# Two layers of attention and experts on one core: ScalarE instead of VectorE copies layer 1's transposed maxima, a slot later for three groups of four; the first item's routing moves back, and TensorE gets more filler products

## The chip, the cores and the metric

The kernel runs on one core of one Trainium2 chip. The metric is the device time of one execution in microseconds (us). Five engines work side by side, each on its own queue of instructions, and wait for each other only through semaphores: TensorE (PE) multiplies and transposes, VectorE (DVE), ScalarE (ACT) and GpSimd (POOL) do the work on elements, SyncE (SP) issues every DMA.

## The reference, cut to what matters

Eight items of 512 tokens with 128 channels go through two layers. Each layer normalizes its input, and adds an attention and an expert block to it.

```python
x = L0_attn_x                                        # (8, 512, 128)
xn = _layernorm(x)
x = x + _L0_attn_ref(xn, ...) + _L0_ffn_ref(xn, ...)  # 16 heads of 64, windows of 64 tokens + 16 kept keys; 8 experts
xn = _layernorm(x)
x = x + _L1_attn_ref(xn, ...) + _L1_ffn_ref(xn, ...)  # 16 heads of 8, causal over 512 tokens; 8 experts
```

The change touches two parts of this. In layer 0's experts the weights of a token come from a routing function:

```python
w = exp(-dist / 0.1) * in_zone
fb_w = exp(-dist / 0.3) * one_hot(top2)   # used where no expert is in the zone
fb_w = fb_w / clip(fb_w.sum(-1), 1e-08)
w = where(no_expert, fb_w, w)
return w / clip(w.sum(-1), 1e-08)
```

In layer 1's attention the softmax takes the maximum of each row off its scores:

```python
att = einsum('bhtd,bhsd->bhts', q, k) * scale
att = softmax(where(causal_mask, -inf, att))
```

## The kernel before, in words

Each engine has one program, written out by hand in `build`. It runs over the items `b`, and within one over layer 0 (two halves `a` of 8 heads) and layer 1. Some of the next item's layer 0 is put into the present item's layer 1. TensorE's results go to seven PSUM banks (an eighth gathers sums). `claims()` lists in program order which job takes a bank and which semaphore count frees it; `bank_plan()` gives each job the bank that was claimed longest ago, and `claim` makes TensorE wait for that bank's last reader.

Layer 1's attention is a loop over 69 slots, which TensorE, ScalarE, GpSimd and VectorE each write out in the same order. The 16 heads are four groups `g` of four, each with 11 rough jobs and 11 score jobs:

- `rough_job(slot)`, slots 0 to 43: raw scores of 11 slots a group (L912, L915, L918), which VectorE reads once for their row maxima (`reduce_max`, L1610).
- At the last slot of a group (`maxima_slot(g)` = 10, 21, 32, 43) VectorE splits the maxima into two bf16 parts in three steps (L1616 to L1618, semaphore `max1_parts`).
- `MAX_TURN` = 1 slot later (11, 22, 33, 44) TensorE transposes them into the bank `("maxT1", g)` (`turn`, L567, reads `mpx1`), and VectorE copies the 8 rows out to `mT1` (L1623, which the profile calls `glc`, since they lie in that tensor's space). SyncE's `rows_group(g)` stores them (L528, `mrows`), and loads them as two more rows of `QS` (L530). A bank or a row that is waited for late holds TensorE.
- `scores_job(slot - 19)`: the scores again, now with the maxima taken off by those two rows (L930, from slot 19; group `g` begins at slot 19 + 11 g, so 19, 30, 41, 52). ScalarE takes the exponential of each (L1166), GpSimd masks it (L1243), and three slots behind the score TensorE multiplies with the values (L946).
- Beside these stand the last experts of layer 1 (slots 5, 11, 14), and of the next item: the transposition of its maxima (slot 15, read by VectorE at 16, L1327), of its tokens (slot 22), its routing product `z` (slot 32; read by VectorE at 33, L1345, which frees its bank for the rough job of slot 35), and its routing steps on VectorE from slot 51 on. The transposed output of two groups (`o1`) is turned back at slot 45.

The first item has no earlier item to hide in, so its layer 0 starts in the open: DMA of weights, `queries`, `rough0`, the maxima, `values0`, the scores (L781 puts the maxima in, L790 multiplies), then on VectorE the routing (`route_distance` to `route_scale`, L1352 to L1394), `moments0` of item 1 (L1253, L1256), and the trimming of the last quarter of the probabilities (L1504, `probs_cut`), for which the row sums on TensorE (L818) wait.

`unread_products(o, n)` (L581) writes n products of 128 columns into a bank before its real job; nobody reads them. They fill time in which TensorE would wait: 30 before the weights are folded, 24 before the first query, 30 before the first transposed maxima, and in the last item 30 before layer 1's tokens are transposed, 24 before the first rough job, and 12, 16 and 12 at the end.

Of the kernel before, what the change touches and what calls it, by code (L numbers as in the profile page):

```python
# [10 lines left out]
BF16 = mybir.dt.bfloat16  # L11
F16 = mybir.dt.float16
ALU = mybir.AluOpType
ACT = mybir.ActivationFunctionType
# [4 lines left out]
S = 512  # L19
# [9 lines left out]
GH = 4  # L29
# [79 lines left out]
def maxima_slot(g):  # L109

    return NMJ * g + NMJ - 1


# [10 lines left out]
def claims():  # L124
# [42 lines left out]
    for b in range(BATCH):  # L167
# [53 lines left out]
        for slot in range(SLOTS):  # L221
            if slot < N1:
                add(b, ("rough1", slot), "max1", slot + 1)
            if 0 <= slot - S_LAG < N1:
                add(b, ("scores1", slot - S_LAG), "probs1_made", slot - S_LAG + 1)
            if 0 <= slot - V_LAG < N1 and (slot - V_LAG) % (2 * NEJ) == TILE_ENDS[0]:
                add(b, ("pv1", (slot - V_LAG) // (2 * NEJ)), "pv1_copied", (slot - V_LAG) // (2 * NEJ) + 1)
            if slot in EXPERT_AT:
                add(b, ("hidden", EXPERT_AT[slot]), "gelu_made", EXPERT_AT[slot] + 1)
            if slot == TURN_MAX and more:  # L230
                add(b + 1, ("maxT", 0), "maxT_copied", 1)
            if slot == TURN_X and more:
                add(b + 1, "xT", "xT_copied", 1)
            if slot == TURN_Z and more:
                add(b + 1, "z", "route0", 1)
            if slot == PM_AT and more:
                add(b + 1, ("pm_scores", 0), "pm_probs", 1)
            if slot == values_slot(NG - 1) and more:
                v_jobs(b + 1, 0, range(1))
            for g in range(NG):  # L240
                if slot == maxima_slot(g) + MAX_TURN:
                    add(b, ("maxT1", g), "maxT1_copied", g + 1)
                if g % 2 and slot == turn_slot(g):
                    add(b, ("o1", g // 2), "o1_ready", g + 1)
# [31 lines left out]
def build(nc, ins, out):  # L276
    plan = PLAN
    with ExitStack() as ctx:
# [20 lines left out]
        def bank(b, job):  # L299
            return banks[:, plan[b, job][0], :]  # L300
# [253 lines left out]
        def _(pe):  # L554
# [124 lines left out]
            pe.wait_ge(s_const, 2)  # L679
            unread_products(bank(0, "xT"), 30)  # L680
            pe.wait_ge(loads["fold"], 32)
# [18 lines left out]
            pe.wait_ge(s_clear, CLEARED)  # L700
            turn_maxima0(first, claim_first, 0, 30)
            pe.wait_ge(s_split, 1)
# [3 lines left out]
            for b in range(BATCH):  # L706
# [146 lines left out]
                if not more:  # L853
                    unread_products(o, 30)
                turn(o, lambda t: xn1[:, t, :], lambda t: pe.wait_ge(sem["xn1_ready"], up("xn1_ready", t + 1)))\
# [6 lines left out]
                if more:  # L862
                    queries(up_next, claim_next, 0, range(Q_SECOND, Q_THIRD))
                o = claim("z1")
                pe.wait_ge(sem["x1T_copied"], up("x1T_copied", 1))
                for t in range(NT):
# [84 lines left out]
                for slot in range(SLOTS):  # L951
# [20 lines left out]
                    for g in range(NG):  # L972
                        if slot == maxima_slot(g) + MAX_TURN:
                            turn(claim(("maxT1", g)), lambda t: mpx1[:, 2 * GH * t:2 * GH * t + P],
# [18 lines left out]
        def _(scalar):  # L993
# [67 lines left out]
            for b in range(BATCH):  # L1061
# [89 lines left out]
                for slot in range(SLOTS):  # L1151
# [7 lines left out]
                    if 0 <= m < N1:  # L1159
                        i, h0, k, w = EXP_JOBS[m % NEJ]  # L1160
                        scalar.wait_ge(sem["scores1_made"], up("scores1_made", m + 1))
                        if m >= RING:
# [3 lines left out]
                        scalar.activation(ring[:, m % RING, 0:w * k], bank(b, ("scores1", m))[:, 0:w * k], ACT.Exp)\  # L1166
                            .then_inc(sem["probs1_made"], 1)
                    if slot == PM_AT + 1 and more:
                        pm_probs(b + 1, 0)
# [78 lines left out]
        def _(dve):  # L1248
# [207 lines left out]
            route_nearest(up_first, 1)  # L1456
            route_fallback(up_first)
            route_choose(up_first)
            route_scale(up_first)
            dve.wait_ge(loads["keep"], 16)  # L1460
            for b in range(BATCH):
# [33 lines left out]

                if more:
                    moments0(up_next)
                if b:
                    add_output(upto(b - 1))
                for a in range(2):  # L1500
# [11 lines left out]
                    for w in range(2):  # L1512
                        dve.reciprocal(rd[:, SEG * w:SEG * (w + 1)], bank(b, ("den", a, w))[:, 0:SEG]).then_inc(sem["rden_made"], 1)
                    weighted(4 * a)
                    if a == 0:
                        queries16(up, 1, range(HH))
                        maxima0(b, 1)
                    if a and b == 0:
                        remainder("w1", w1, 4)
# [86 lines left out]
                for slot in range(SLOTS):  # L1606
# [5 lines left out]
                    for g in range(NG):  # L1612
                        if slot == maxima_slot(g):
# [4 lines left out]
                            step(up, "max1_parts", dve.tensor_copy(mp1[:, :, 1, :], mx1[:, 1, :, :]))  # L1618
                        if slot == maxima_slot(g) + MAX_TURN:
                            dve.wait_ge(sem["maxT1_made"], up("maxT1_made", g + 1))  # L1620
                            if g >= 2:
                                dve.wait_ge(sem[f"max1_stored{g % 2}"], up(f"max1_stored{g % 2}", 16 * (g // 2)))
                            dve.tensor_copy(mT1[:, g % 2, :], bank(b, ("maxT1", g)).bitcast(BF16)[0:2 * GH, 0:S]).then_inc(sem["maxT1_copied"], 1)  # L1623
                        if g % 2 and slot == turn_slot(g) + 1:
# [109 lines left out]
```

## Time and profile before

| | us |
|---|---|
| runs, median (lowest to highest) of 3 | 1144.82 (1143.27 to 1150.44) |
| the profiled execution | 1142.81 |
| its span, first to last instruction | 1140.8 |
| TensorE, VectorE, ScalarE, GpSimd busy | 1072.9, 798.9, 561.3, 243.3 |
| mean granted clock of TensorE | 0.991 |

The profile is of one execution. The span leaves 2.0 us of that execution out, before the first and behind the last instruction. An item takes some 137 us and looks the same for items 1 to 6; numbers below are mostly read from item 1, whose slots begin at 265 us. In a row of the timeline a count (x4) merges neighbours of one form, and the time in brackets is the idle time of the engine ahead of it, with what ended it; PE's weight loads (PEld) are rows of their own. Granted clock 1.00 is 2.4 GHz, 0.50 is 1.2 GHz.

### The profile page before, as it was taken

The numbers are of one execution on the slowest core, as the hardware profiler recorded it, in microseconds if no ns is written. First come the engines' busy times: TensorE is split into PE (matmuls) and PEld (weight loads), VectorE is DVE, ScalarE is ACT, GpSimd is POOL, SyncE is SP. The second block draws the span as 40 slices with busy tenths as digits, with TensorE's granted clock in tenths as the row PEclk, the third lists the DMA queues.
The fourth block names the chain that finished last, engine by engine and source line by source line (L and its number), as shares of the span: only waits on it lengthen the run. The fifth ranks groups of instructions, "written<-read, shape, count | busy, mean of one in ns | idle before, by whom it ended". The sixth has DMA issues, their size and how long they took to land.

```text
span 1140.8 us, 34742 instructions
## 1 busy us (share of the span) xinstructions
PE 1072.9 (94%) x14634; PEld 776.2 (68%) x14690; DVE 798.9 (70%) x1987; ACT 561.3 (49%) x1033; POOL 243.3 (21%) x535
## 2 busy tenths in 40 slices
PE   7799999999999999999999999999989999999887
PEld 6578747777477864778557774677746777477763
DVE  7768776577766785766867678667776677765673
ACT  5434465264643547335563455634466264643235
POOL 3211043110422014120240203411043110412013
PEclk8899999999999999999999999999999999999899
DMA  8000310003100220003010040100400003000120
GB/s 300 21 4 8 94 27 21 4 27 75 25 22 4 75 40 12 22 3 98 18 30 4 2 98 18 31 3 3 99 27 20 4 24 77 17 21 5 67 47 11
DMA packets 34814, 43.01 MB, mean 38 GB/s; under 512 B 3706, under 2 KB 29314, under 8 KB 34626
## 3 DMA queue, kind: packets, MB, share of 16 engines
q1 hardware_dynamic: 34660, 40.79, 13.1%
q8 instruction: 117, 1.92, 0.7%
q14 instruction: 37, 0.30, 0.1%
HBM read 25.57 MB, written 15.20 MB: 36 GB/s over the span
## 4 chain that ended last, share of the span: by engine, by line
PE 75%; DVE 14%; issue 4%; POOL 3%; ACT 3%; DMA 1%; POOLq 0%; DVEq 0%; ACTq 0%
PE banks L574 10%; DVE mx L1610 9%; PE banks L558 8%; PE banks L559 7%; PE banks L560 7%; PE banks L946 7%; PE banks L721 5%; PE banks L930 4%; PE banks L918 3%; PE banks L762 3%; PE banks L790 3%; PE banks L567 3%; POOL big L1224 2%; PE banks L818 2%; PE banks L741 2%
## 5 line engine op out<-in xcount | busy, mean ns | idle before, releaser
L1610 DVE TENSOR_REDUCE mx<-banks 128x1 f32<-128x384 f32 (+3 forms) x352 | 204.0, 632 | 74.0 <-PE banks L918 72.6
L1166 ACT ACTIVATE big<-banks 128x512 f32<-128x512 f32 (+1 forms) x352 | 177.7, 559 | 102.4 <-PE banks L930 100.1
L1243 POOL TENSOR_SCALAR_AFFINE_SELECT big<-big 128x128 f32<-128x128 f32 (+2 forms) x352 | 122.6, 348 | 424.9 <-ACT big L1166 415.0
L996 ACT ACTIVATE big<-banks 128x512 f32<-128x512 f32 x192 | 114.6, 599 | 139.9 <-PE banks L560 126.1
L1224 POOL TENSOR_SCALAR_AFFINE_SELECT big<-big 64x512 f32<-64x512 f32 x96 | 67.1, 699 | 310.1 <-ACT big L1083 299.5
L918 PE MATMUL banks<-KS,QS 96*128 96x384 bf16 (+3 forms) x512 | 117.0, 299 | 4.1 <-DVE mx L1610 1.8
L930 PE MATMUL banks<-QS,KS 98*128 98x256 bf16 (+3 forms) x512 | 114.6, 300 | 2.7 <-DMA QS<-mrows 2.2
L1068 ACT ACTIVATE act<-banks 128x512 f32<-128x512 f32 x64 | 38.5, 601 | 131.8 <-PE banks L560 131.8
L946 PE MATMUL banks<-big 128*32 128x512 f32 (+3 forms) x1024 | 95.5, 445 | 7.6 <-POOL big L1243 7.3
L1140 ACT ACTIVATE act<-banks,small 128x512 f32<-128x512 f32 x64 | 44.0, 688 | 92.5 <-PE banks L560 92.5
L1485 DVE SCALAR_TENSOR_TENSOR x<-banks,rt,x 128x128 f32<-128x128 f32 x256 | 71.9, 343 | 9.8 <-PE banks L721 8.4
L915 PE MATMUL banks<-mask,identb 128*128 128x128 bf16 x384 | 74.3, 221 | 2.8 <-DVE rt L1345 2.8
L930 PEld LDWEIGHTS banks<-QS,KS 98*128 98x128 bf16 x512 | 44.6, 97 | 40.7 <-ACT big L1166 17.6
L721 PE MATMUL banks<-wd,glc 128*128 128x128 f32 x512 | 70.8, 282 | 0.0
L574 PEld LDWEIGHTS banks<-w,act 128*128 128x128 f32 x512 | 66.8, 191 | 5.1 <-ACT act L1140 0.3
L721 PEld LDWEIGHTS banks<-wd,glc 128*128 128x128 f32 x512 | 65.3, 193 | 5.4 <-issue 0.2
L574 PE MATMUL banks<-w,act 128*128 128x128 f32 x512 | 67.5, 275 | 0.0
L1494 DVE TENSOR_TENSOR oT<-banks,spread 128x512 f32<-128x512 f32 x64 | 41.9, 686 | 31.9 <-PE banks L574 20.3
L915 PEld LDWEIGHTS banks<-mask,identb 128*128 128x128 bf16 x384 | 35.4, 97 | 41.1 <-DVE mx L1610 26.3
L574 PE MATMUL banks<-wo,oT 128*128 128x128 f32 x512 | 63.1, 277 | 0.0
L574 PEld LDWEIGHTS banks<-wo,oT 128*128 128x128 f32 x512 | 59.7, 192 | 1.4 <-DVE oT L1494 1.4
L918 PEld LDWEIGHTS banks<-KS,QS 96*128 96x128 bf16 x512 | 44.8, 98 | 18.5
(227 smaller groups left out, 2134.2 us busy)
## 6 DMA issues: line engine op xcount, KB each, us to landing
scratch<-big SPq DMA_DIRECT2D x16, 384.0 KB, 2.8
QS<-scratch SPq DMA_DIRECT2D x32, 192.0 KB, 3.9
KS<-scratch SPq DMA_DIRECT2D x32, 192.0 KB, 4.4
scratch<-big SPq DMA_DIRECT2D x16, 256.0 KB, 2.6
xin<-in_x SPq DMA_DIRECT2D x8, 256.0 KB, 2.8
x<-in_x SPq DMA_DIRECT2D x8, 256.0 KB, 3.1
scratch<-big SPq DMA_DIRECT2D x16, 128.0 KB, 2.2
out<-hn SPq DMA_DIRECT2D x8, 256.0 KB, 2.4
```

Source lines behind the costliest of these rows:

```text
L558: pe.matmul(o, w[0], m[0], start=first, stop=False, skip_group_check=True)
L574: mm = pe.matmul(ysum[:, P * t:P * (t + 1)], tokens[:, P * t:P * (t + 1)], w, start=(first and t == 0), stop=last, skip_group_check=True)
L721: mm = pe.matmul(o[:, P * t:P * (t + 1)], glc[:, e % 2, P * t:P * (t + 1)], wd[:, e, :], start=True, stop=True)
L915: pe.matmul(o[:, w * j + w - P:w * (j + 1)], identb[:, :], mask1[:, 0:P], start=(j == 0), stop=False, skip_group_check=True)
L918: mm = pe.matmul(o[:, w * j:w * (j + 1)], QS[0:MROW, g % LOADED, h0 + j, P * t:P * (t + 1)], KS[0:MROW, g % LOADED, h0 + j, 0:w], start=Fa ...
L930: mm = pe.matmul(o[:, w * j:w * (j + 1)], KS[0:MROW + 2, g % LOADED, h0 + j, P * i:P * (i + 1)], QS[0:MROW + 2, g % LOADED, h0 + j, P * i: ...
L946: mm = pe.matmul(o[32 * h:32 * h + 32, P * i:S], v1[:, i, GH * g + h, :], ring[:, (NEJ * g + n) % RING, w * (h - h0):w * (h - h0 + 1)], st ...
L996: scalar.activation(dst, src, ACT.Copy).then_inc(sem[done], 1)
L1166: scalar.activation(ring[:, m % RING, 0:w * k], bank(b, ("scores1", m))[:, 0:w * k], ACT.Exp)\
L1224: pool.affine_select(out=block_, in_=block_, compare_op=ALU.is_ge, fill=0.0, base=0, pattern=[[0, HH], [1, SEG]], channel_multiplier=-1).t ...
L1243: pool.affine_select(out=block_, in_=block_, compare_op=ALU.is_ge, fill=0.0, base=0, pattern=[[0, k], [1, P]], channel_multiplier=-1).then ...
L1610: dve.reduce_max(mx1[:, 0, t, h0:h0 + k], bank(b, ("rough1", slot))[:, 0:w * k].rearrange("p (h k) -> p h k", h=k), AX)\
```

## The change

It has four parts.

1. ScalarE copies the transposed maxima (`ACT.Copy`, behind the slot's exponential), no longer VectorE. The slot of transposition and copy is a function, `maxima_turn(g)`: 11 for group 0 as before, and 23, 34, 45 for the others, a slot later than before. The claims move with it.
2. The first item's routing is cut: `route_fallback`, `route_choose` and `route_scale` (14 small steps, L1375 to L1394) come behind the reciprocals of the first half, ahead of `weighted(0)`, which reads them.
3. In the first item `moments0` of item 1 (8 instructions) comes behind `maxima0(0, 1)` instead of ahead of the trimming.
4. More filler products: 52 for 30 before the folded weights, 64 for 30 before the first transposed maxima, in the last item 60 for 30 before layer 1's tokens, and 10 new ones before its gate product (`z1`).

```diff
+def maxima_turn(g):
+
+    return maxima_slot(g) + (MAX_TURN if g == 0 else MAX_TURN + 1)
...
             for g in range(NG):
-                if slot == maxima_slot(g) + MAX_TURN:
+                if slot == maxima_turn(g):
                     add(b, ("maxT1", g), "maxT1_copied", g + 1)
...
-            unread_products(bank(0, "xT"), 30)
+            unread_products(bank(0, "xT"), 52)
...
-            turn_maxima0(first, claim_first, 0, 30)
+            turn_maxima0(first, claim_first, 0, 64)
...
                 o = claim("x1T")
                 if not more:
-                    unread_products(o, 30)
+                    unread_products(o, 60)
...
                 o = claim("z1")
+                if not more:
+                    unread_products(o, 10)
...
+                    for g in range(NG):
+                        if slot == maxima_turn(g):
+                            scalar.wait_ge(sem["maxT1_made"], up("maxT1_made", g + 1))
+                            if g >= 2:
+                                scalar.wait_ge(sem[f"max1_stored{g % 2}"], up(f"max1_stored{g % 2}", 16 * (g // 2)))
+                            scalar.activation(mT1[:, g % 2, :], bank(b, ("maxT1", g)).bitcast(BF16)[0:2 * GH, 0:S], ACT.Copy)\
+                                .then_inc(sem["maxT1_copied"], 1)
...
             route_nearest(up_first, 0)
             route_nearest(up_first, 1)
-            route_fallback(up_first)
-            route_choose(up_first)
-            route_scale(up_first)
...
-                if more:
-                    moments0(up_next)
                 if b:
+                    if more:
+                        moments0(up_next)
                     add_output(upto(b - 1))
...
+                    if a == 0 and b == 0:
+                        route_fallback(up)
+                        route_choose(up)
+                        route_scale(up)
                     weighted(4 * a)
                     if a == 0:
                         queries16(up, 1, range(HH))
                         maxima0(b, 1)
+                        if b == 0:
+                            moments0(up_next)
...
-                        if slot == maxima_slot(g) + MAX_TURN:
-                            dve.wait_ge(sem["maxT1_made"], up("maxT1_made", g + 1))
-                            if g >= 2:
-                                dve.wait_ge(sem[f"max1_stored{g % 2}"], up(f"max1_stored{g % 2}", 16 * (g // 2)))
-                            dve.tensor_copy(mT1[:, g % 2, :], bank(b, ("maxT1", g)).bitcast(BF16)[0:2 * GH, 0:S]).then_inc(sem["maxT1_copied"], 1)
```

TensorE's program in an item's slots 22 to 24, before: the scores of slot 22 (L930), the transposition of the next item's tokens (`small,xn`), and that of group 1's maxima (`identb,mpx`), ahead of slot 23's rough job (L915, L918) and scores.

```order
L930 MATMUL banks<-QS,KS 128x512
L567 MATMUL banks<-small,xn 128x128 x4
L567 MATMUL banks<-identb,mpx 128x128 x4
L915 MATMUL banks<-mask,identb 128x128 x2
L918 MATMUL banks<-KS,QS 128x256 x2
L930 MATMUL banks<-QS,KS 128x384
L915 MATMUL banks<-mask,identb 128x128 x2
```

The same place now (the line numbers are 5 to 7 higher):

```order
L937 MATMUL banks<-QS,KS 128x512
L572 MATMUL banks<-small,xn 128x128 x4
L922 MATMUL banks<-mask,identb 128x128 x2
L925 MATMUL banks<-KS,QS 128x256 x2
L937 MATMUL banks<-QS,KS 128x384
L572 MATMUL banks<-identb,mpx 128x128 x4
L922 MATMUL banks<-mask,identb 128x128 x2
```

The transposition of the maxima has moved behind slot 23's rough job and scores.

TensorE in slots 44 to 47, before: the transposition of group 3's maxima comes ahead of the scores of slot 45 and the output's transposition (`small,oT`).

```order
L930 MATMUL banks<-QS,KS 128x512
L567 MATMUL banks<-identb,mpx 128x128 x4
L930 MATMUL banks<-QS,KS 128x384
L567 MATMUL banks<-small,oT 128x128 x4
L930 MATMUL banks<-QS,KS 128x384 x2
```

And now:

```order
L937 MATMUL banks<-QS,KS 128x512
L937 MATMUL banks<-QS,KS 128x384
L572 MATMUL banks<-small,oT 128x128 x4
L572 MATMUL banks<-identb,mpx 128x128 x4
L937 MATMUL banks<-QS,KS 128x384 x2
```

It has moved behind both.

VectorE in the first item, now: the trimming (L1515, before L1504) follows the last step of `route_nearest` (L1383) at once, and the 14 steps begin (L1389) behind the reciprocals (L1524). Before, they and item 1's moments stood between L1383's counterpart and the trimming.

```order
L1383 TENSOR_TENSOR rt<-rt,rw 128x32
L1515 TENSOR_TENSOR big<-big,keep 128x512
L1480 SCALAR_TENSOR_TENSOR glu<-act,banks 128x512
L1485 TENSOR_TENSOR glc<-glu,banks 128x512
L1480 SCALAR_TENSOR_TENSOR glu<-act,banks 128x512
L1485 TENSOR_TENSOR glc<-glu,banks 128x512
L1524 RECIPROCAL rd<-banks 128x64 x2
L1389 TENSOR_TENSOR rt<-rt 128x32
L1390 TENSOR_TENSOR rt<-rt 128x32
L1391 TENSOR_REDUCE rw<-rt 128x4
```

```order
L1390 TENSOR_TENSOR rt<-rt,rw 128x32
L1394 TENSOR_SCALAR rt<-rt 128x32
L1253 BN_STATS st<-xin 128x6 x4
L1256 BN_AGGR mv<-st 128x2 x4
L1504 TENSOR_TENSOR big<-big,keep 128x512
L1469 SCALAR_TENSOR_TENSOR glu<-act,banks 128x512
```

The second piece is the program before: the last two of the 14 steps, the moments and the trimming, in one row.

## Rows read from the trace of the kernel before

**Rows 1.** the page, part 1: busy us, share of the span, instructions

```profile
PE 1072.9 (94%) x14634; PEld 776.2 (68%) x14690; DVE 798.9 (70%) x1987; ACT 561.3 (49%) x1033; POOL 243.3 (21%) x535
```

**Rows 2.** waits, whole run: who waited for whom, us, times, longest

```profile
PE banks L567 <- DVE mpx L1618: 17.7, 24, 1.4
PEld banks L930 <- DMA QS<-mrows: 10.5, 16, 1.5
```

**Rows 3.** timeline, TensorE, the slots of item 1: start, us, operation, idle before

```profile
274.74 0.33 PE L918 MATMUL banks<-KS,QS 96*128 96x384 bf16 x1
...
280.37 0.38 PE L567 MATMUL banks<-identb,mpx 128*128 128x128 bf16 x4 [1.08 <-DVE mpx L1618]
...
280.58 0.28 PE L915 MATMUL banks<-mask,identb 128*128 128x128 bf16 x2
...
281.08 0.28 PE L915 MATMUL banks<-mask,identb 128*128 128x128 bf16 x2
...
291.20 0.28 PE L915 MATMUL banks<-mask,identb 128*128 128x128 bf16 x2 [0.40 <-DVE rt L1345]
...
299.55 0.38 PE L567 MATMUL banks<-identb,mpx 128*128 128x128 bf16 x4 [0.70 <-DVE mpx L1618]
...
303.86 0.60 PE L930 MATMUL banks<-QS,KS 98*128 98x512 bf16 x2
```

**Rows 4.** timeline, VectorE, the same slots

```profile
273.17 0.40 DVE L1623 COPY glc<-banks 8x512 bf16<-8x512 bf16 x1
...
275.17 1.00 DVE L1610 TENSOR_REDUCE mx<-banks 128x1 f32<-128x384 f32 x2
...
290.58 0.40 DVE L1623 COPY glc<-banks 8x512 bf16<-8x512 bf16 x1
```

**Rows 5.** timeline, ScalarE, the same slots

```profile
272.12 1.28 ACT L1166 ACT_TABLE_LOAD   x1
...
276.81 1.59 ACT L1166 ACTIVATE big<-banks 128x512 f32<-128x512 f32 x3 [3.40 <-PE banks L930]
...
298.71 0.59 ACT L996 ACTIVATE oT<-banks 128x512 f32<-128x512 f32 x1
```

**Rows 6.** timeline, SyncE's queue, group 3 of item 1; last line: landing of its tile

```profile
301.75 0.22 SPq L530 DMA_DIRECT2D QS<-mrows  x1
...
DMA to landing us min/median/max: 1.4/1.4/1.4
```

**Rows 7.** timeline, TensorE, the start-up and item 0

```profile
26.62 1.85 PE L581 MATMUL banks<-identb 128*128 128x128 bf16 x30
...
31.05 0.40 PE L567 MATMUL banks<-identb,mpx 128*128 128x128 bf16 x4 [2.58 <-DVE mpx L1321]
...
36.87 0.62 PE L781 MATMUL banks<-QS,neg 98*64 98x512 bf16 x4
...
47.71 1.68 PE L818 MATMUL banks<-big,esel 64*32 64x64 f32 x128 [4.11 <-DVE big L1504]
```

**Rows 8.** timeline, VectorE, GpSimd and SyncE's queue, item 0

```profile
41.59 0.19 DVE L1375 TENSOR_TENSOR rt<-rt 128x32 f32<-128x32 f32 x1
...
39.29 4.58 POOL L1224 TENSOR_SCALAR_AFFINE_SELECT big<-big 64x512 f32<-64x512 f32 x6 [25.77 <-ACT big L1083]
...
34.21 0.24 SPq L481 DMA_DIRECT2D QS<-mrows  x1
```

**Rows 9.** windows: busy time of each engine, granted clock (PEclk), DMA share, GB/s

```profile
30.00:36.00 6.00, 4.88 (x17) 3.81 (x19) 4.67 (x10) 1.90 (x4) 0.00 (x0) 0.72 0.08 22
45.00:55.00 10.00, 7.29 (x151) 6.42 (x152) 8.32 (x26) 2.19 (x4) 3.19 (x6) 0.83 0.01 2
1064.00:1074.00 10.00, 9.04 (x34) 7.42 (x35) 6.32 (x18) 1.23 (x2) 0.00 (x0) 0.66 0.03 9
```

**Rows 10.** timeline, TensorE, the last item behind its layer 0

```profile
1064.18 1.10 PE L567 MATMUL banks<-small,hn 128*128 128x128 f32 x4 [2.10 <-DVE hn L1261]
...
1066.06 1.84 PE L867 MATMUL banks<-small,xT 128*128 128x8 f32 x8 [0.78 <-ACT xT L996]
```

More of the change, by code:

```diff
@@ L1167, in _ @@
                             .then_inc(sem["probs1_made"], 1)
+                    for g in range(NG):
+                        if slot == maxima_turn(g):
+                            scalar.wait_ge(sem["maxT1_made"], up("maxT1_made", g + 1))
[3 more added lines that the diff above has]
+                                .then_inc(sem["maxT1_copied"], 1)
                     if slot == PM_AT + 1 and more:
@@ L1618, in _ @@
                             step(up, "max1_parts", dve.tensor_copy(mp1[:, :, 1, :], mx1[:, 1, :, :]))
-                        if slot == maxima_slot(g) + MAX_TURN:
-                            dve.wait_ge(sem["maxT1_made"], up("maxT1_made", g + 1))
-                            if g >= 2:
-                                dve.wait_ge(sem[f"max1_stored{g % 2}"], up(f"max1_stored{g % 2}", 16 * (g // 2)))
-                            dve.tensor_copy(mT1[:, g % 2, :], bank(b, ("maxT1", g)).bitcast(BF16)[0:2 * GH, 0:S]).then_inc(sem["maxT1_copied"], 1)
                         if g % 2 and slot == turn_slot(g) + 1:
```

## The prediction

> **What bounds the kernel now.** I read the page's busy times first, then the waits, then the timelines of one item, engine by engine, and last windows of the granted clock. TensorE is busy for 94% of the span, VectorE for 70%, ScalarE for 49% [rows 1]. So the time falls only where TensorE waits, or where it runs at half its clock. The waits name two kinds that the change can reach: TensorE waited 24 times, 17.7 us in all, for the maxima that it is to transpose, and some of its score products waited for the rows that come back by DMA [rows 2]. In the timeline of item 1 the three waits of each item are seen with their place; two stand among the moved transpositions, 1.08 us at group 1 and 0.70 us at group 3, and a wait of 0.40 us for VectorE's first routing step (L1345) stands in between [rows 3]. The first item has one long wait: 4.11 us for the trimming on VectorE [rows 7]. Three stretches lose clock [rows 9].
>
> **Slots of layer 1, per item.** Each instruction keeps its work; only the order and the engine differ.
>
> Group 0 keeps its slot. VectorE loses a copy of 0.40 us, in whose place its next reduction begins 0.33 us later than it might [rows 4]. VectorE is the late engine here, so one would book 0.33 us. But the reduction at 275.17 reads a product that began at 274.74 and took 0.33 us, so ended at 275.07 [rows 3, 4]: TensorE, which had been held until the maxima came, is just as late. VectorE would reach it early and wait. I book 0.05 us; the bounds are 0 and 0.33.
>
> Group 1: TensorE sat idle for 1.08 us until 280.37. Now slot 23's rough job and scores come first; they took from 280.58 to 281.08, 0.50 us [rows 3], and fit into the wait. The maxima come when they came before. Gain 0.50 us.
>
> Group 2: VectorE's copy at 290.58 stood ahead of the routing step that freed the bank for which TensorE waited 0.40 us, until 291.20 [rows 3, 4]. Without the copy that step comes some 0.33 us earlier. TensorE has part of its own queue ahead of it, so I book 0.25 us, in seven items (the last has no next item); bounds 0.15 and 0.33.
>
> Group 3: the transposition waited 0.70 us, until 299.55 [rows 3]. Now the scores of slot 45 and the output's transposition come first. The latter reads what ScalarE copied from 298.71 to 299.30 [rows 5], so it starts at about 299.34, 0.21 us ahead of the old start, and the score product (some 0.17 us, an estimate: a third of slot 23's 0.50) falls into the wait. TensorE leaves the place 0.38 us earlier.
>
> The rows that these transpositions feed come later, though. The trace has no copy of 8x512 on ScalarE; its copy of a whole bank took 0.59 us [rows 5], VectorE's of these 8 rows 0.40 us [rows 4]. These are my ends, and I take 0.60, since only the length of a row has made a difference in this kernel's rows of one engine. At group 3 the transposition is now issued at about 299.8 (behind 0.44 us of the other one) instead of 299.55, and the copy takes 0.2 us longer: the rows come some 0.4 us later. Before, the load into QS was issued at 301.75, and a load of this tile landed 1.4 us after issue, so at 303.2; the first score product that needs it began at 303.86 [rows 3, 6]. The spare time of 0.7 us shrinks by 0.4 and by the 0.38 that TensorE has gained, and is gone: a stall of about 0.1 us. I book 0.28 us for group 3. Groups 1 and 2 begin their scores seven slots behind the new transposition (5 us and more by the same rows), against some 3.5 us for copy and two DMAs, so nothing is late there.
>
> ScalarE's own queue: in each item four copies of 0.60 us, 2.4 us, into an engine that is idle half the time; behind each wait the next exponential, GpSimd's mask and TensorE's value product. Its Copy of group 0 stands between the last Gelu and the table load. The transposed rows were there by 273.17, when VectorE began to read them [rows 4]; 0.60 and the load's 1.28 us end at 275.1, and the first exponential came at 276.81 [rows 5]. It costs nothing; without that cover of 1.7 us it would delay the first masks.
>
> Sum: 0.05 + 0.50 + 0.25 + 0.28 = 1.08 us in seven items, 0.83 in the last, 8.4 us. From the item 1 that I read I take off a little for the items whose DMA was slow at group 3, and book 8.0 us. SyncE's queue keeps its order.
>
> A rule of the Trainium skill speaks against this part: the page "ScalarE: Activation LUTs", section "Rules for kernel authors", says to leave plain elementwise work to VectorE, which it calls up to about 3x faster in bf16. By the rows the ratio is 1.5 (0.40 against 0.59 us) [rows 4, 5]. By the rule a copy would take some 1.2 us, the rows of group 3 would come about 1 us late, and that item's sum would be about 0.2 instead of 1.08 us, the forecast some 6 us higher.
>
> **The first item.** The 64 fillers: 30 took 1.85 us from 26.62 [rows 7], 0.062 us each, so 64 end at 30.6. The transposition behind them started at 31.05, when VectorE let it [rows 7]. They delay nothing, and TensorE is idle for 0.5 instead of 2.6 us. The window of 30 to 36 us has a clock of 0.72 [rows 9], 1.7 us lost at 6 x 0.28. With the clock held the products of `values0` end 1.6 us earlier. But the scores behind them need rows whose load was issued at 34.21 [rows 8]; landing 1.4 us later (as the rows above did) it lets them start near 35.7 instead of 36.87 [rows 7]. I book 1.1 us.
>
> The row sums (L818) waited until 47.71 for the trimming. The 14 steps began at 41.59 [rows 8], and the moments follow them; without both the trimming can start at 41.6. Then GpSimd's masks are the late one: 39.29 + 4.58 = 43.87 [rows 8], so the sums start at 43.95, 3.75 us earlier. What is late next: the 14 steps (3.0 to 4.1 us) now run while TensorE has products of its own for 8 heads; `weighted(0)` must free a bank for the seventh of them. By my count of starts this is a tie, and could cost up to 0.9 us. The moments, 1.2 us, go in front of work for which VectorE later waited more than 2 us for TensorE, and are hidden.
>
> The wait of 4.11 us also cost clock: 0.83 over 10 us [rows 9] is 1.7 us lost. The wait that stays is under 0.5 us, so I book 1.4 us. The 52 fillers in front are worth nothing to me: what follows waits for VectorE (bounds: 0.6 us late, 1.2 us early). Sum of the first item 1.1 + 3.75 + 1.4 = 6.2 us.
>
> **The last item.** Layer 1's tokens are transposed after an idle 2.10 us, at 1064.18, and then 8 gate products take 1.84 us [rows 10]; the clock from 1064 to 1074 is 0.66 [rows 9], 3.4 us lost. 60 fillers last 3.7 us instead of 1.85, and end before 1064.18. Ten more cover the next 0.78 us. With the clock held nearly all of the 3.4 us returns, less what then waits for the rotated queries and keys, which VectorE makes and DMA carries: I book 2.6 us, bounds 0 and 3.4.
>
> **Sum.** 8.0 + 6.2 + 2.6 = 16.8 us. Against the profiled execution's 1142.8 us this gives 1126.0; the median of the runs was 2.0 us above it, so 1128.0 us.
>
> **Rivals.** (a) The fillers do not hold the clock, at the start or in the last item. For it: the clock here fell after idle times of 2 us [rows 9, 10], and shorter ones stay. Against it: they stay at 0.5 us or less. It costs 1.1 + 0.6 + 2.6, about 5 us: 1133. Chance 0.14.
>
> (b) The rows bind. ScalarE's copy ends later than I think, at group 3 of each item, and the new order returns nothing there and costs up to 0.4 us. For it: the spare time was only 0.7 us, and 16 weight loads ended their idle time on these rows already [rows 2, 6]. Time: 8 x 0.7 = 5.6 us more, 1134. Chance 0.12.
>
> (c) Slower than before: the same mechanism at groups 1, 2 and 3. Each of the 24 first score products stands for the rows. It needs a copy so late that each waits 0.7 us only to undo the gains (16.8 / 24), and 1.2 us to make the kernel 1% slower, some 1155 us. It decides once a copy ends over 2 us behind VectorE's at groups 1 and 2. Against it: ScalarE is half idle, and only one exponential stands ahead. Chance 0.04.
>
> (d) The change does not do what it says: the new cycle of banks makes TensorE wait for ScalarE's copy or an exponential in the very places that are freed. Then only the first and last item gain, 8.8 us: 1136. Chance 0.05.
>
> (e) More than I booked: VectorE's 0.33 us at group 0 comes through, and the first fillers hold the clock up to the first query (1.2 us). 1128.0 - 2.2 - 1.2 = 1124.5. Chance 0.10.
>
> **How the numbers follow.** The forecast has 0.55. A measurement can tell about 1% (11.4 us) from no change, so faster means below 1133.4. The forecast, (e) and half of (a) and (b) lie below: 0.55 + 0.10 + 0.13 less a little for their spread, 0.74. (c) gives slower 0.04, the rest is 0.22. The range runs from 1120 ((e) with the whole 3.4 us of the last item, in runs as quick as the profiled one) to 1139 ((a) and (b) together).
>
> **What would show it.** Right, if in the new trace TensorE's wait at group 1's transposition is some 0.5 us instead of 1.08, none is left at L1345's counterpart over 0.2 us, group 3's transposition does not wait, the row sums of item 0 start near 43 us and wait for GpSimd, and the three windows show a clock near 1. Wrong, if the score products at slots 30, 41 or 52 wait for rows by 0.5 us or more, if the clock windows keep their dips, or if the seventh product of the 8 heads waits in item 0.

## The result, and the profile after

| us | before | after |
|---|---|---|
| median of 8 runs each (lowest to highest) | 1143.2 (1140.8 to 1150.4) | 1137.05 (1133.9 to 1141.6) |
| profiled execution, its span | 1142.8, 1140.8 | 1137.4, 1135.6 |
| TensorE, VectorE, ScalarE busy | 1072.9, 798.9, 561.3 | 1082.7, 785.2, 576.3 |

The ratio is 0.9945, 95% interval 0.9923 to 0.9967: faster by 0.55%, about 6 us, where 16.8 were forecast. The time lies in the range, but within 1% of before, a case to which I had given 0.22. One of the nine executions of after_again (below) was slow, 1472.8 us at a granted clock of 0.65, and is left out of its ratio.

The waits of after, whole run: who waited for whom, us, times, longest. Lines moved: L567 is L572, L930 L937, L918 L925, L1610 L1627, L818 L823.

```profile
PE banks L572 <- DVE mpx L1635: 7.8, 16, 0.7
...
PE banks L937 <- DMA QS<-mrows: 4.7, 12, 0.8
...
PE banks L572 <- ACT oT L1003: 3.4, 8, 0.4
...
PE banks L937 <- DVE mx L1627: 2.5, 7, 0.4
...
PEld banks L937 <- DMA QS<-mrows: 13.1, 16, 1.4
```

The waits for the maxima fell from 17.7 us to 7.8 [rows 2]. But two rows belong to the new order: 3.4 us for the copied output (L1003), and 2.5 us, seven times, for a reduction of VectorE (L1627). Before, seven waits of 0.40 us at L915 for L1345 [rows 3] were of this kind; they are gone. The waits for the rows have grown: by the products (PE) from 2.2 to 4.7 us, by the weight loads (PEld) from 10.5 [rows 2] to 13.1.

TensorE in item 1 of after: the transposition of group 1's maxima; slots 34 to 36, with group 2's; then group 3's.

```profile
276.02 0.38 PE L572 MATMUL banks<-identb,mpx 128*128 128x128 bf16 x4 [0.59 <-DVE mpx L1635]
...
285.85 0.39 PE L572 MATMUL banks<-identb,mpx 128*128 128x128 bf16 x4
286.31 0.28 PE L922 MATMUL banks<-mask,identb 128*128 128x128 bf16 x2
...
287.56 0.34 PE L937 MATMUL banks<-QS,KS 98*128 98x384 bf16 x1 [0.35 <-DVE mx L1627]
...
295.07 0.63 PE L572 MATMUL banks<-small,oT 128*128 128x128 f32 x4 [0.42 <-ACT oT L1003]
295.54 0.39 PE L572 MATMUL banks<-identb,mpx 128*128 128x128 bf16 x4
```

VectorE and ScalarE there, group 2:

```profile
285.40 0.69 DVE L1627 TENSOR_REDUCE mx<-banks 128x4 f32<-128x512 f32 x1 [0.88 <-PE banks L925]
286.01 0.24 DVE L1359 TENSOR_SCALAR rt<-banks,small 128x32 f32<-128x32 f32 x1
...
286.81 1.75 DVE L1627 TENSOR_REDUCE mx<-banks 128x2 f32<-128x512 f32 x3
...
286.44 0.57 ACT L1180 ACTIVATE glc<-banks 8x512 bf16<-8x512 bf16 x1
```

L1359 (before: L1345), VectorE's first routing step, follows the reduction ahead of it at once, and slot 35 (286.31) does not wait for it. But the scores of slot 36 wait until 287.56. The order of banks tells for what. `bank_plan()` gives each job the bank claimed longest ago. In before, that was, for those scores, the bank of group 2's maxima, copied long since. In after the maxima are claimed behind slot 34's jobs, and the oldest bank is that of slot 34's rough scores, which VectorE's reduction of 286.81 has to free first.

To see where in an item time is won and lost, I subtracted, for each of the 352 exponentials of layer 1 (44 an item), its start in after from its start in before. Call this the lead. Where it grows, after gains time. The lead in us, by the exponential's number in the item (number n belongs to slot n + 18):

| | 1 | 11 | 17 | 25 | 32 | 44 |
|---|---|---|---|---|---|---|
| after, item 1 | 4.15 | 4.75 | 4.88 | 4.37 | 4.61 | 4.49 |
| after, item 6 | 3.94 | 4.44 | 4.59 | 4.07 | 4.31 | 3.72 |
| turn2_old (below), item 1 | 6.17 | 6.74 | 6.99 | 6.99 | 7.24 | 7.12 |

In after it grows by 0.5 to 0.65 us around group 1, falls by 0.52 from the 17th to the 25th (items 0 to 6), and grows by 0.24 at group 3. Behind the 32nd it falls, by 0.12 to 0.24 in three items and 0.6 to 0.8 in three others, where the rows are waited for (in the remaining two before's own rows were late). Over the slots of all items it grows by 2.8 us, not 8.0.

The first item of after, TensorE:

```profile
31.50 0.40 PE L572 MATMUL banks<-identb,mpx 128*128 128x128 bf16 x4 [0.69 <-DVE mpx L1335]
...
36.39 0.62 PE L786 MATMUL banks<-QS,neg 98*64 98x512 bf16 x4 [0.55 <-DMA QS<-mrows]
...
43.83 1.45 PE L823 MATMUL banks<-big,esel 64*32 64x64 f32 x124 [0.72 <-POOL big L1238]
46.51 0.30 PE L823 MATMUL banks<-big,esel 64*32 64x64 f32 x4 [1.24 <-issue]
```

The row sums begin 3.9 us earlier than in [rows 7] and wait for GpSimd, as said; but their last four products come 1.24 us late, and TensorE waits for nothing that the profile shows ("issue"). The windows of the granted clock:

```profile
12.00:19.00 7.00, 5.70 (x37) 4.71 (x36) 6.87 (x14) 2.76 (x6) 1.53 (x1) 0.51 1.04 398
30.00:36.00 6.00, 5.15 (x34) 3.39 (x31) 5.21 (x11) 2.51 (x5) 0.00 (x0) 1.00 0.03 9
45.00:55.00 10.00, 8.77 (x98) 6.71 (x85) 7.32 (x28) 4.92 (x9) 0.00 (x0) 1.00 0.01 2
633.00:637.00 4.00, 4.00 (x37) 2.96 (x38) 3.10 (x8) 0.60 (x1) 0.00 (x0) 0.57 0.01 4
1060.00:1070.00 10.00, 9.31 (x54) 7.57 (x53) 7.50 (x19) 1.78 (x4) 0.05 (x1) 0.83 0.06 20
```

The first two dips of [rows 9] are gone, the last is halved, and there is a new one at 633 us, 1.7 us lost. It follows a wait for "issue" in item 4's hidden row sums:

```profile
628.78 1.45 PE L823 MATMUL banks<-big,esel 64*32 64x64 f32 x124 [0.23 <-POOL big L1238]
631.97 0.30 PE L823 MATMUL banks<-big,esel 64*32 64x64 f32 x4 [1.74 <-issue]
```

So the 5.2 us between the two spans are 3.6 of the first item up to layer 1's first exponential, 2.8 of the slots and 1.2 of the last item's layer 0 and head, less 2.4 lost between items (1.7 of them clock). This sum is of one profile each.

### The profile page after: what moved, and what is told of

It is laid out like the page before. It is cut to its first block, busy times and chain, and to the rows that moved or that the text cites. A ratio compares the mean times of both kernels' runs of the same rounds, so it can differ in the third digit from the quotient of the medians.

```text
span 1135.6 us, 34999 instructions
## 1 busy us (share of the span) xinstructions
PE 1082.7 (95%) x14786; PEld 778.3 (69%) x14786; DVE 785.2 (69%) x1955; ACT 576.3 (51%) x1065; POOL 246.1 (22%) x535
## 4 chain that ended last, share of the span: by engine, by line
PE 74%; DVE 13%; ACT 3%; issue 3%; DMA 3%; POOL 3%; POOLq 0%; SPq 0%; DVEq 0%; ACTq 0%
PE banks L579 10%; DVE mx L1627 9%; PE banks L563 8%; PE banks L564 7%; PE banks L565 7%; PE banks L953 5%; PE banks L726 5%; PE banks L937 4%; PE banks L795 3%; PE banks L572 3%; PE banks L767 3%; PE banks L925 3%; POOL big L1238 2%; PE banks L823 2%; PE banks L746 2%
## 5 line engine op out<-in xcount | busy, mean ns | idle before, releaser
L1627 DVE TENSOR_REDUCE mx<-banks 128x1 f32<-128x384 f32 (+3 forms) x352 | 203.6, 635 | 79.2 <-PE banks L925 78.0
L1257 POOL TENSOR_SCALAR_AFFINE_SELECT big<-big 128x128 f32<-128x128 f32 (+2 forms) x352 | 125.1, 355 | 419.6 <-ACT big L1173 409.0
L1003 ACT ACTIVATE big<-banks 128x512 f32<-128x512 f32 x192 | 114.6, 599 | 135.2 <-PE banks L565 121.4
L937 PE MATMUL banks<-QS,KS 98*128 98x256 bf16 (+3 forms) x512 | 113.4, 301 | 7.3 <-DMA QS<-mrows 4.7
L925 PE MATMUL banks<-KS,QS 96*128 96x384 bf16 (+3 forms) x512 | 117.0, 299 | 0.0
L937 PEld LDWEIGHTS banks<-QS,KS 98*128 98x128 bf16 x512 | 43.7, 97 | 48.7 <-ACT big L1173 18.8
L726 PE MATMUL banks<-wd,glc 128*128 128x128 f32 x512 | 69.9, 279 | 0.0
L726 PEld LDWEIGHTS banks<-wd,glc 128*128 128x128 f32 x512 | 64.5, 191 | 5.3
L925 PEld LDWEIGHTS banks<-KS,QS 96*128 96x128 bf16 x512 | 44.8, 98 | 18.4
```

What stands on the lines that cost most here:

```text
L726: mm = pe.matmul(o[:, P * t:P * (t + 1)], glc[:, e % 2, P * t:P * (t + 1)], wd[:, e, :], start=True, stop=True)
L925: mm = pe.matmul(o[:, w * j:w * (j + 1)], QS[0:MROW, g % LOADED, h0 + j, P * t:P * (t + 1)], KS[0:MROW, g % LOADED, h0 + j, 0:w], start=Fa ...
L937: mm = pe.matmul(o[:, w * j:w * (j + 1)], KS[0:MROW + 2, g % LOADED, h0 + j, P * i:P * (i + 1)], QS[0:MROW + 2, g % LOADED, h0 + j, P * i: ...
L1003: scalar.activation(dst, src, ACT.Copy).then_inc(sem[done], 1)
L1257: pool.affine_select(out=block_, in_=block_, compare_op=ALU.is_ge, fill=0.0, base=0, pattern=[[0, k], [1, P]], channel_multiplier=-1).then ...
L1627: dve.reduce_max(mx1[:, 0, t, h0:h0 + k], bank(b, ("rough1", slot))[:, 0:w * k].rearrange("p (h k) -> p h k", h=k), AX)\
```

## The experiments

Sixteen runs of fourteen new kernels (after and turn1_only were run twice), each beside before on the same chip. Four chips took part, and before's median differed between them by 4 us: 1142.6 us beside slots_only, ends_only, turn2_old and dve_copy; 1144.7 beside turn1_only, act_old_slots, routing_only and no_last_fill; 1140.9 beside turn1_nofill, turn1_fill30_64, before_fillers and after_again; 1144.9 beside the other four. So between chips the ratios say more than the medians. "Rows" is TensorE's total wait for the rows in layer 1 (<- DMA QS<-mrows, PE alone; before has 2.2 us).

| kernel | median us | ratio to before, 95% | rows us |
|---|---|---|---|
| slots_only: part 1 alone | 1141.2 | 0.9990 (0.9975 to 1.0004) | 5.8 |
| ends_only: parts 2 to 4 | 1138.6 | 0.9967 (0.9952 to 0.9981) | 1.9 |
| act_old_slots: ends_only, ScalarE copies | 1135.7 | 0.9919 (0.9893 to 0.9946) | 3.8 |
| dve_copy: after, VectorE copies | 1137.9 | 0.9957 (0.9942 to 0.9972) | 3.1 |
| turn2_old: after, group 2 at slot 33 | 1132.0 | 0.9918 (0.9889 to 0.9947) | 5.7 |
| turn3_later: that, group 3 at slot 46 | 1136.3 | 0.9925 (0.9897 to 0.9953) | 7.5 |
| turn1_only: groups 2, 3 at 33, 44 | 1130.3 | 0.9871 (0.9843 to 0.9898) | 2.4 |
| turn1_again: the same | 1133.3 | 0.9891 (0.9867 to 0.9914) | 4.2 |
| turn1_lastfill: old first fillers | 1131.8 | 0.9880 (0.9853 to 0.9908) | 2.9 |
| turn1_nofill: all fillers old | 1131.1 | 0.9904 (0.9884 to 0.9925) | 3.3 |
| turn1_fill30_64: 64 the only new | 1132.2 | 0.9916 (0.9896 to 0.9937) | 4.5 |
| routing_only: parts 2 and 3 | 1137.7 | 0.9933 (0.9908 to 0.9958) | 2.9 |
| no_last_fill: after, old last fillers | 1138.6 | 0.9940 (0.9917 to 0.9962) | 4.7 |
| before_fillers: before, 52 and 64 | 1144.9 | 1.0034 (1.0020 to 1.0047) | 2.0 |
| before_lastfill: before, 60 and 10 | 1143.8 | 0.9988 (0.9967 to 1.0008) | 3.9 |
| after_again | 1136.6 | 0.9952 (0.9935 to 0.9968) | 9.0 |

**The change in two halves.** slots_only takes parts 2 to 4 back, ends_only part 1 (`tensor_copy` on VectorE again, `maxima_slot(g) + MAX_TURN`).

> Part 1 alone (engine and slots of the copy), routing, moments and fillers as before. Theory A, from the trace of after: the later slot of group 2 gives slot 36's scores a bank that only VectorE's reduction of slot 34 frees, TensorE waits 0.35 us there in every item, and the late rows of group 3 cost some 0.25 us; what is left of the 1.08 us an item is about 0.35, so 2.8 us below before (ratio 0.9975), the wait of 0.35 us standing 8 times. The prediction's sum (rival): 8.4 us, ratio 0.9927, no such wait.

> Parts 2 to 4 alone (routing, moments, fillers); VectorE copies the maxima in the old slots. Theory: the first item gains 3.6 us at its end and the last item's fillers some 1.3 us, as the trace of after has them, 4.9 us in all (ratio 0.9957), with the three waits for mpx and the one for L1345 back in each item. The prediction's sum (rival): 8.8 us, ratio 0.9923.

Part 1 alone gives 1.4 us, less even than the 2.8 expected, and can't be told from nothing; the forecast's 0.9927 is excluded. The wait of slot 36 for VectorE's reduction stands there too, seven times, 2.6 us in all. The rest gives about 4 us, not 8.8. The profile of slots_only shows a cost that I had not reckoned with, here in item 5 at group 3:

```profile
849.85 1.04 PE L935 MATMUL banks<-QS,KS 98*128 98x512 bf16 x2 [1.36 <-DMA QS<-mrows]
...
850.00:857.00 7.00, 7.00 (x30) 1.93 (x32) 4.74 (x25) 3.58 (x9) 1.82 (x6) 0.53 0.13 37
```

A row that is late by 1.36 us is followed by 7 us at a clock of 0.53: that costs 3.3 us more. It is not the rule. Of the eleven waits of over 1 us for the rows in layer 1, in all profiles together, two were followed by a low clock, this one and one of 1.24 us in routing_only.

**Group 2 put back.**

```diff
-    return maxima_slot(g) + (MAX_TURN if g == 0 else MAX_TURN + 1)
+    return maxima_slot(g) + (MAX_TURN if g in (0, 2) else MAX_TURN + 1)
```

> After, with group 2's transposition and copy back in slot 33, groups 1 and 3 a slot later as in after. Theory A: scores of slot 36 wait for the copied maxima's bank again, which is long free, so the 0.35 us for VectorE's reduction go in every item, 2.8 us less than after, about 1134. Rival B: VectorE is the bound of the stretch from slot 33 to 36, and the wait only goes back to the bank of slot 35 (0.3 to 0.4 us for the first routing step); the time is that of after.

In the trace theory A holds. TensorE in item 1, transposition of group 2 and slots 34 to 36:

```profile
283.25 0.39 PE L572 MATMUL banks<-identb,mpx 128*128 128x128 bf16 x4
...
284.21 0.28 PE L922 MATMUL banks<-mask,identb 128*128 128x128 bf16 x2
...
284.94 0.33 PE L937 MATMUL banks<-QS,KS 98*128 98x384 bf16 x1
```

The row "L937 <- DVE mx" is gone from the waits, slot 35 waits neither, and the lead from the 17th to the 25th exponential, which fell by 0.52 us in after, stays level in items 0 to 2 and 4 to 6. Against after it grows by 0.40 to 0.53 us there in items 0 to 6, some 3.5 us in all. By the ratios turn2_old is 3.1 us faster than after, though the two intervals overlap; with group 3 put back as well (next), 0.9871 and 0.9891, they no longer do.

**Group 3.** turn1_only puts it back too; turn3_later moves it one slot on.

```diff
+    return maxima_slot(g) + (MAX_TURN + 1 if g == 1 else MAX_TURN)
```

```diff
+    return maxima_slot(g) + (MAX_TURN, MAX_TURN + 1, MAX_TURN, MAX_TURN + 2)[g]
```

> After, with groups 2 and 3 back in their old slots (33, 44); group 1 alone stays a slot later, the copy on ScalarE. Theory: at group 3 the later slot gives 0.24 us an item and makes the rows of QS late, which cost 5.7 us of waits in the run with group 2 put back, and clock behind the longest of them. So the waits for QS<-mrows fall below 3.5 us, the wait of 0.70 us for mpx comes back 8 times, and the time is within 1 us of the run with group 2 put back (about 1132). Rival: the rows are late because their DMAs are slow now and then, whatever the slot; then only the 0.24 us are lost, 1134, with the waits above 4.5 us.

> Groups 0 and 2 in their old slots, group 1 one slot later, group 3 two slots later (slot 46). If the rows of group 3 bind once its transposition is a slot late, as the theory has it, one slot more (some 0.45 us) comes through nearly whole: waits for QS<-mrows 3 to 4 us above those of the run with group 3 at slot 45 (5.7 us), with a low clock behind some of them; 4 us above it or more (1136). Rival: they are late only when their DMA is slow; then 0.5 to 1 us more.

Waits of turn1_only:

```profile
PE banks L572 <- DVE mpx L1635: 13.6, 24, 0.7
...
PE banks L937 <- DMA QS<-mrows: 2.4, 8, 0.6
```

TensorE waits 5.9 us more for the maxima than in turn2_old and the kernel is no slower: 0.9871 and 0.9891 in its two runs, against 0.9918. The lead of one over the other says why: the later slot of group 3 gives 0.24 us in each item and loses 0.10 to 0.13 us to the rows in four items and 0.6 to 1.6 us in the other four, so it costs 1.9 us in all. No item of turn1_only waits for rows at group 3; what is left, 0.2 to 0.6 us, is all at group 0. turn2_old waited there in four items (0.53 to 1.5 us), turn3_later in all eight (0.35 to 1.36). So the rows bind through the slot, and a slow DMA makes it worse: the load followed its store by 1.29 us in the median of 576 cases in all profiles, but by 1.75 to 3.3 us in 66 of them. The second slot cost 1.8 us in the rows' waits, half of what I expected.

turn1_only and act_old_slots differ in group 1's slot alone and ran on one chip. Between the 4th and the 7th exponential the later slot gains 0.40 to 0.50 us in seven items and 0.19 in item 0, 3.1 us in all, where 0.50 us an item were forecast. The medians are 5.4 us apart (the intervals just touch); 1.3 us of that, by the profiles, is a late row of act_old_slots.

**The engine alone.** act_old_slots against ends_only, and dve_copy against after.

> Parts 2 to 4 and the copy on ScalarE, all groups in their old slots: against the run with VectorE's copy in those slots (ends_only, 1138.6) it is the engine alone. The prediction's terms for the engine: 0.05 at group 0 and 0.25 at group 2 in seven items, 2.2 us in all, the wait for L1345's bank at 0.1 us or less instead of 0.39: 1136.4. Rival: ScalarE's copy is 0.2 us longer than VectorE's and the rows' waits grow by as much as is gained: 1138.6, QS<-mrows above 3.5 us against 1.9.

> After, with the copy on VectorE again, in after's new slots. If ScalarE's slower copy is what makes TensorE wait for the rows (4.7 us for QS<-mrows in after), those waits fall to some 3 us or less, and the time is up to 1.5 us below after. If VectorE's place is what counts, VectorE's steps behind the copy come 0.33 us later, slot 36 waits some 0.7 instead of 0.35 us, and the time is 2 to 3 us above after.

In the old slots TensorE's wait for L1345's bank is gone. From the 15th to the 17th exponential ScalarE's copy gains 0.32 us over VectorE's in items 0 to 6, where 0.25 were forecast. Over all its slots it gains 0.2 to 0.6 us in six items and loses 0.6 and 1.0 in two: 1.0 us in all by the profiles. The ratios, of two chips, are 5.5 us apart and their intervals do not touch, while the two profiled executions lie the other way round (1138.2 and 1136.4 us). What makes up the rest stays open. In after's slots the engines are equal (0.8 us apart, intervals overlap): slot 36 waits either way (2.4 and 2.5 us), and the rows' waits fell from 4.7 to 3.1 us with VectorE.

**Fillers and the first item.**

> Parts 2 and 3 alone (routing steps and moments of the first item), old fillers, slots and engine. The prediction's terms: 3.75 us for the trimming and 1.4 us of clock, less what the 14 steps hold up. By the trace of after it is 3.4 us and 1.7 us, so about 1138 to 1139 (ratio 0.996), with the low clock at 31 to 35 us and at 1066 to 1073 us still there and the one at 48 us gone. Rival: the fillers make the start; without them the time is 1141 or more.

> After, without part 4 in the last item (30 fillers as before, none ahead of the gate product). Theory: the last item has 3.4 us of lost clock again where after's profile lost 1.7 (low clock 6.8 instead of 3.4 us near 1065), so 1.7 us above after, up to 3.4 if after's own low stretch is a matter of the run. The prediction's 2.6 us is the rival of the same sign; a third: no difference, as TensorE idles for the same VectorE in both.

> The quickest kernel so far (group 1 alone a slot later, 1130.3) with all fillers as before (30, 30, 30, none). Theory: the new fillers are worth at most 1 us, since the runs without them start the first exponential of layer 1 at 135.2 to 138.4 us as those with them (135.7 to 136.9) and the last item's fillers moved that item by 0.3 us; so 1130 to 1131.5, and the low clock at 30 to 35 us is there again. Rival, the prediction's: the fillers hold the clock, 1.1 us at the start and 2.6 us in the last item; without them 1134.

> The same with the 64 fillers ahead of the first transposed maxima alone; 30 ahead of the folded weights and none new in the last item. Theory: the 64 take away the low stretch at 30 to 35 us (1.7 us) and keep up to 1.1 us of it, while the other fillers do nothing: 1129.5 to 1130.5. Rival: the time is that of the kernel without fillers within 0.5 us, since VectorE and the loaded rows set the start.

> Before, with the fillers of the first item alone (52 and 64). The wait of 4 us for the trimming stays. Theory: the first item is 0 to 1.1 us quicker; a ratio of 0.999 to 1.000. Rival: the 52 fillers move TensorE's stretches of low clock and the places where it waits for instructions, to no gain: 1.000 or above.

> The same with the last item's fillers (60 and 10) but the first item's as before (30 and 30). Theory: the first item's fillers only shift the places where TensorE waits for instructions (one of them, 1.2 to 1.5 us, into the first item's row sums), so without them the first exponential of layer 1 comes 0.5 to 0.8 us sooner and the time is 0 to 1.5 us below the one with all fillers, with the waits for instructions at the same row sums as before (items 1, 3, 5). Rival: the 64 fillers hold the clock of 30 to 36 us, worth 1.1 us, and the time is 1 us above.

> Before, with the last item's new fillers alone (60 for 30, and 10). The prediction's term is 2.6 us (ratio 0.9977). Theory, from the low clock near 1065 us in 14 profiles (3.4 us of it saved on average with them, so 1.7 us, and 0.3 us of waiting): ratio 0.998 to 0.999. Rival: nothing, 1.000.

> Group 1 alone a slot later, all of after's fillers, beside the two filler variants on one chip: 1130.3 before, ratio 0.987 to 0.991.

> After once more, beside the quickest kernels on one chip. Theory (bank of slot 36 0.52 us in seven items, late rows at group 3): 5 to 7 us above the kernels with group 1 alone a slot later, ratio to before 0.993 to 0.996.

Parts 2 and 3 alone have the whole effect of ends_only, or more. The first item's fillers alone made the kernel before 0.34% slower. In its profile the clock stayed low for 10 us from 46 us on, from near the end of the wait for the trimming (3.68 us, until 47.07) and across an "issue" wait of 1.4 us:

```profile
46.00:56.00 10.00, 7.51 (x144) 6.46 (x145) 6.20 (x16) 1.07 (x2) 3.20 (x6) 0.52 0.01 3
```

With the routing moved, layer 1's first exponential came at 134.7 to 135.2 us in the three profiles with the old first fillers, at 135.4 to 136.9 us in the ten with both new numbers (and at 137.9 with the 64 alone). The rise of some 3 us without fillers, the rival under turn1_nofill, did not come: turn1_again, turn1_lastfill and turn1_nofill can't be told apart. I had also expected turn1_nofill to have the low clock near 31 us again. It has not, though TensorE idles there for as long as in before:

```profile
32.15 0.40 PE L572 MATMUL banks<-identb,mpx 128*128 128x128 bf16 x4 [2.58 <-DVE mpx L1333]
...
30.00:36.00 6.00, 3.85 (x19) 2.76 (x19) 5.24 (x12) 2.36 (x5) 0.00 (x0) 1.00 0.02 4
```

The last item's fillers shorten the stretch from item 6's last exponential to item 7's first: 101.4 to 103.1 us in eleven profiles with them (median 102.6), 102.6 to 103.9 in seven without (median 103.6). That is 1.0 us; in the times (no_last_fill beside after, before_lastfill beside before) it can't be seen. after_again is as after; TensorE waited 9.0 us for its rows.

## Why the prediction was wrong

**Group 0, 0.05 us, and its copy that costs nothing:** no gain or cost of note; 0.2 to 0.3 us are now waited for the rows in most items. **Group 1, 0.50 us:** right in kind and nearly in size; the wait is 0.59 instead of 1.08 us, and the later slot by itself gains 0.40 to 0.50 us in seven items.

**Group 2, 0.25 us: this step failed.** The freed bank of slot 35 came as I had worked it out (0.32 us in act_old_slots). But I looked only at the wait that was there, not at what the later claim does to the banks behind it. One slot on, slot 36 waits for VectorE's reduction and gives 0.52 us back, in seven items 3.6 us, a term that the sum put at nothing; turn2_old shows it. Rival (d) had the bank cycle, but with ScalarE as the late one.

**Group 3, 0.28 us:** the order worked out (+0.24, the 0.42 us wait for `oT` in place of 0.70), and in a quiet item the rows are late by 0.1 us, as booked (0.10 to 0.13 in turn2_old beside turn1_only). The size of the tail was wrong: I took "a little" off for slow DMAs. From the 32nd to the last exponential the lead loses some 0.6 us or more in three of eight items, with 1.36 us in slots_only and its clock behind it. Rival (b) was true in kind, at a quarter to two thirds of its 5.6 us (1.5 us of lead lost there in after, 3.7 in after_again). One of my signs of being wrong was there: in three items the scores of slot 52 waited 0.5 us or more for their rows.

**ScalarE's copy:** 0.60 estimated, 0.57 to 0.59 measured, against 0.40 on VectorE. In the old slots the slower engine was the better place, since on VectorE the copy stood ahead of the step that frees a bank. The Trainium skill, "ScalarE: Activation LUTs", section "Rules for kernel authors", calls VectorE up to about 3x faster for elementwise work in bf16; for this copy these runs show about 1.45x.

**The first item, 6.2 us: 3.6.** The trimming's wait went (4.11 to 0.72), 3.4 of the 3.75 us. The clock terms (1.1 + 1.4) came only in part: the dips at 31 and 48 us are gone, but the first query's products ran at half clock as before and the queries ended 0.44 us later, the scores waited for their rows until 36.39 (1.1 became 0.5), and the "issue" wait took 1.24. With the old fillers the first item of routing_only gained 4.1 and of turn1_nofill 4.4 us: the fillers, which I had counted as the holders of the clock, gave nothing net. The dip that they were to remove was read from one profile, and in turn1_nofill it is missing without them. So 1.1 us of the sum, and the ground given for rival (a), that the clock fell after idle times of 2 us, rest on something that does not come every time. The tie of the seventh product cost nothing to speak of.

**The last item, 2.6 us: about 1.0.** In six of eleven profiles with the fillers half of the 3.4 us of lost clock stayed, though in after TensorE idled for only 0.43 us there; and in three of the seven without them only half was lost to begin with.

The chances were wrong in the same way: I summed three gains that each had a rival, and treated the rivals as alternatives. Parts of (a), (b) and (d) came together. That the time lies in the range is partly luck: its upper end was (a) and (b) in full, and some 3.6 us went instead to a bank for which it had no room. Two small slips: the costs given for (a), 1.1, 0.6 and 2.6, add up to 4.3 us, not to about 5, and those of (e) to 1124.6.

## What to carry to other kernels

When an operation that claims a buffer from a rotating pool moves by one place, claims behind it can get another predecessor, as slot 36 did here: list which reader frees each bank, before and after, not only at the wait that is to go. Keep a late row's spare time even if its wait looks free: here one round trip by DMA in nine was slow, and two of eleven stalls of over 1 us cost clock besides. Of this change the parts that pay are the later slot of group 1 alone, the first item's routing and, as far as shown, ScalarE's copy: 0.987 to 0.992 of before in five runs of four kernels that differ in fillers only, or 9 to 14 us by the medians.

## What the runs showed of the hardware

TensorE's long "issue" waits, those in the row sums above all, stand at fixed places in its program. Counting the records of its weight loads, they come at the 3106th, 6894th and 10682nd in before and turn1_nofill, 3788 apart, and (the last two) in slots_only, routing_only, before_lastfill and turn1_lastfill, each time in the row sums, where 128 short products come in 1.7 us [rows 7]. With the first item's 56 more fillers they come at the 623rd, 5064th and 8852nd in every kernel that has them. With 34 more (turn1_fill30_64) they come at the 1275th and again the 5064th, and that one is outside the row sums (L726). The same sums in before, item 1:

```profile
221.27 1.14 PE L818 MATMUL banks<-big,esel 64*32 64x64 f32 x92 [0.23 <-POOL big L1224]
224.29 0.62 PE L818 MATMUL banks<-big,esel 64*32 64x64 f32 x36 [1.89 <-issue]
```

The break sits behind 92 products there, behind 124 in after. So fillers, whatever they do to the clock, also decide which item meets such a wait of 1.0 to 2.0 us. That the wait is for instructions being loaded is my reading; no run tried it. In seven of the eleven profiles with both new numbers in the first item a dip of the clock came with one of these waits in the middle of the run, in one of the six with the old numbers.

The clock's dips in the start-up and the last item differ between profiles of the same kernel. Near 1060 us turn1_only has none, turn1_again one of 3.4 us. At the start after has 6.8 us at half clock, from 12 us on, and after_again 3.4 us. The Trainium skill, "TensorE: Matmul & The Clock Gate", section "Part 1: The HAM clock gate", says that the slow start differs from run to run of one kernel; these two profiles agree. So a dip read from one profile is no term to be booked whole.
